# Edge counts of a graph layer in pairs of 16-wide strips, nine one-hots an instruction from doubled 16-bit keys

**Trace summary.** How to read it: one execution, slowest core, us unless ns; L and a number is a source line. 1 busy time by engine, 2 the same in 40 slices (tenths; PEclk the granted TensorE clock), 3 DMA queues, 4 the chain that set the end, 5 groups by cost and what they waited for, 6 DMA issues and landing times.

```text
span 930.5 us, 17335 instructions
## 1 busy us (share of the span) xinstructions
PE 837.2 (90%) x6283; PEld 687.9 (74%) x6340; DVE 647.0 (70%) x1256; ACT 414.1 (45%) x589; POOL 307.5 (33%) x294
## 2 busy tenths in 40 slices
PE   1668998999999999998279799999999999999994
PEld 1445887777777777787278688888988889888892
DVE  6999546655666666687889686687666786666840
ACT  1542322334344435213158465556545566455630
POOL 2001101000000000232138777786867754343421
PEclk9987999999999999997579899999999999999998
DMA  4000020011111100544189897977777987778410
GB/s 133 1 1 1 1 91 1 4 42 45 45 45 45 44 1 0 181 157 139 54 301 384 308 307 271 322 266 249 252 238 292 308 256 258 259 244 305 143 39 19
DMA packets 74068, 140.78 MB, mean 151 GB/s; under 512 B 8330, under 2 KB 12758, under 8 KB 74036
## 3 DMA queue, kind: packets, MB, share of 16 engines
q1 hardware_dynamic: 66980, 119.85, 37.9%
q0 software_dynamic: 7056, 20.51, 6.6%
HBM read 130.03 MB, written 12.54 MB: 153 GB/s over the span
## 4 chain that ended last, share of the span: by engine, by line
PE 61%; DVE 14%; issue 10%; POOL 7%; DMA 6%; ACT 1%; POOLq 1%; SPq 0%; DVEq 0%; ACTq 0%
PE ps L1446 8%; PE ps L1333 7%; PE ps L1322 7%; DVE slots L853 5%; PE ps L1453 5%; PE ps L1451 5%; PE ps L1241 5%; DMA out<-new_sum,idx_sum 5%; PE ps L1379 5%; PE ps L1319 4%; PE ps L1336 3%; PE ps L1468 3%; PE ps L1469 3%; PE ps L1472 3%; DVE oh_lo L801 3%
## 5 line engine op out<-in xcount | busy, mean ns | idle before, releaser
L1024 DVE TENSOR_TENSOR w_l<-raw,w_r 128x2048 bf16<-128x2048 f32 x96 | 217.6, 2281 | 0.3 <-ACT w_r L670 0.3
L670 ACT ACTIVATE w_r<-raw 128x2048 fp32r<-128x2048 f32 x96 | 181.3, 1907 | 0.3 <-DMA raw<-in_L_ffn_wo 0.3
L1446 PE MATMUL ps<-xT_r,w_r 128*128 128x224 f32 x1024 | 148.4, 288 | 12.4 <-DVE h_f L1147 8.0
L1451 PE MATMUL ps<-xT_l,w_r 128*128 128x0 bf16 x1024 | 156.1, 232 | 0.0
L1453 PE MATMUL ps<-xT_r,w_l 128*128 128x0 bf16 x1024 | 154.9, 233 | 0.0
L1446 PEld LDWEIGHTS ps<-xT_r,w_r 128*128 128x128 f32 x1024 | 127.3, 194 | 11.1 <-DVE h_f L1147 8.7
L462 POOL TENSOR_TENSOR pow_out<-pow_in,minus_half 128x9 f32<-128x9 f32 (+1 forms) x11 | 18.7, 1698 | 264.6 <-DVE pow_in L1004 261.4
L1468 PE MATMUL ps<-w_r,hT_r 128*128 128x512 f32 x232 | 101.4, 437 | 0.2 <-DVE hT_l L1153 0.2
L1451 PEld LDWEIGHTS ps<-xT_l,w_r 128*128 128x128 bf16 x1024 | 96.9, 98 | 3.1
L1453 PEld LDWEIGHTS ps<-xT_r,w_l 128*128 128x128 bf16 x1024 | 97.8, 97 | 0.1
L1469 PE MATMUL ps<-w_r,hT_l 128*128 128x512 f32 x232 | 91.3, 394 | 0.0
(11 more groups left out here) (267 smaller groups left out, 1616.1 us busy)
## 6 DMA issues: line engine op xcount, KB each, us to landing
raw<-in_L_ffn_w SPq DMA_DIRECT2D x64, 1024.0 KB, 6.6
raw<-in_L_ffn_wo SPq DMA_DIRECT2D x32, 1024.0 KB, 6.0
raw<-in_L_gnn_W SPq DMA_DIRECT2D x16, 512.0 KB, 4.0
x_in<-in_x SPq DMA_DIRECT2D x1, 2304.0 KB
x_re<-in_x SPq DMA_DIRECT2D x9, 256.0 KB, 3.0
xn_rows<-xn SPq DMA_DIRECT2D x9, 256.0 KB, 2.1
out<-xt SPq DMA_DIRECT2D x9, 256.0 KB
grow<-xn_rows,idx_now POOLq DMA_INDIRECT x34, 6.2
```

Of the source, the lines that this page charges most:

```text
L670: s.activation(w_r[:, m, half, :], raw[piece][:, :], ACT.Copy).then_inc(rounded[piece], 1)
L1024: V.tensor_tensor(w_l[:, m, half, :], raw[piece][:, :], w_r[:, m, half, :].bitcast(F32), ALU.subtract).then_inc(rested[piece], 1)
L1446: T.matmul(into(j), w_r[:, mat, half, lo:lo + P], xT_r[:, k, :], start=j == 0 and k == 0, stop=False)
L1451: T.matmul(into(j).shape_from_register(wide), w_top[:, mat, half, 2 * lo + 1:2 * (lo + P):2], xT_l[:, k, :].shape_from_register(wide), sta ...
```

**Starting point.**

| what | value |
|---|---|
| time, median of 3 runs | 932.23 us (931.11 to 935.39) |
| profiled execution: its own time / its span | 932.24 us / 930.5 us |
| PE, VectorE, ScalarE busy | 90%, 70%, 45% of the span |
| mean granted TensorE clock | 0.956 of full speed |
| first matmul of the aggregation | 98.42 us from the span's start |
| 13 to 37 us: PE / VectorE / ScalarE busy, granted clock | 10.18 / 22.73 / 11.03 us of 24, 1.00 |
| 50 to 60 us: the same | 6.93 / 10.00 / 3.53 us of 10, 0.66 |
| 60 to 70 us: the same | 6.30 / 10.00 / 5.84 us of 10, 0.98 |
| aggregation, 100 to 130 us: the same | 30.00 / 15.56 / 8.53 us of 30, 1.00 |

**Reference program.**

```python
x = x + gnn(layernorm(x), src, dst, W1, b1, W2, b2)
x = x + moe(layernorm(x), wg, w0, w1, wo)        # 16 experts, top 2

def conv(x, W, b):                               # used twice in gnn, relu between
    msgs = x[src] * (dinv[src] * dinv[dst])[:, None]
    return segment_sum(msgs, dst, num_segments=n) @ W + b
# dinv = 1/sqrt(number of edges with this dst, plus the loop)
```

**Patch.** The 40 windows of 32 destinations become 40 pairs of two 16-wide strips. A pair has nine one-hots of 160 columns: the tiles 0, 1, 2, 3 for the first strip and 1, 2, 3, 4, 5 for the second. All nine are made by one tensor_tensor comparison, whose second input is the keys, each stored twice side by side in 16 bits; eight low one-hots are also made by one instruction. TensorE does three matmuls of 320 columns and three of 160 in place of six of 320. Positions and keys are worked out in 16-bit, and whether the edges fit is found by counting the keys that were captured. Three pairs and the first 24 low tiles are made ahead of the branch. ScalarE no longer centres x; VectorE makes the centred, scaled x (`make_xs`) after the loop, and ScalarE rounds it.

```diff
-    W = 32
-    NW = NP // W
-    U = 6
+    W = 16
+    PAIR = 2 * W
+    NV = NP // W
+    NW = NP // PAIR
+    U = 4
     SETS = 4
-    EC = ET + U
+    BATCH = 8
+    SPAN = 6
+    SLOT_TILE = (0, 1, 1, 2, 2, 3, 3, 4, 5)
+    K = len(SLOT_TILE)
...
             def low_tiles(begin, end):
-                for j in range(begin, min(end, ET)):
-                    V.tensor_scalar(oh_lo[:, j, :], iota_h[:, 0:P], lo_c[:, j:j + 1], None, ALU.is_equal)
-
+                for j in range(begin, min(end, ET), BATCH):
+                    V.tensor_tensor(oh_lo[:, j:j + BATCH, :].rearrange("p j (n o) -> p j n o", o=2),
+                                    iota_h[:, 0:P].rearrange("p (n o) -> p n o", o=2).unsqueeze(1).broadcast_to([P, BATCH, P // 2, 2]),
+                                    twice(lo_c[:, j:j + BATCH, :], P), ALU.is_equal)
+
+            def one_hots(into, keys):
+                n = keys.shape[1]
+                return V.tensor_tensor(into.rearrange("p j (n o) -> p j n o", o=2),
+                                       iota_h[:, :].rearrange("p (n o) -> p n o", o=2).unsqueeze(1).broadcast_to([P, n, HW // 2, 2]),
+                                       twice(keys, HW), ALU.is_equal)
+
+            def pair_one_hots(w):
+                one_hots(slots[:, w % SETS, :, :], kw[:, w * K:(w + 1) * K, :]).then_inc(oh_ready, 1)
+
+            low_tiles(0, LEAD)
             v.wait_ge(selected, 1)
...
+            then(V.tensor_copy(kw[:, :, :], ps[:, 2, 0:NW * K].unsqueeze(2).broadcast_to([P, NW * K, 2])))
+            pair_one_hots(0)
+            then(V.tensor_scalar(fits[:, 0, :], kw[:, :, 0], HW + 0.5, None, ALU.is_lt))
+            V.scalar_tensor_tensor(fits[:, 1, :], kw[:, :, 0], 0.5, fits[:, 0, :], ALU.is_gt, ALU.mult).then_inc(fits_ready, 1)
...
+            for w in range(2, AHEAD):
+                pair_one_hots(w)
...
+            def make_xs(t):
+                q = next(q for q, (a, b) in enumerate(CHUNK_TILES) if a <= t < b)
+                v.wait_ge(scl_ready, q + 1)
+                if t >= 2:
+                    v.wait_ge(xs_ready, t - 1)
+                V.tensor_scalar(xs_f[:, t % 2, :], x_in[:, t, :], ln_neg[:, t:t + 1], scl[:, t:t + 1], ALU.add,
+                                ALU.mult).then_inc(xs_made, 1)
+
             def split_xs(t):
                 v.wait_ge(xs_round, t + 1)
-                V.scalar_tensor_tensor(xs_l[:, t, :], x_in[:, t, :], scl[:, t:t + 1], xs_r[:, t, :].bitcast(F32), ALU.mult,
-                                       ALU.subtract).then_inc(xs_ready, 1)
+                V.tensor_tensor(xs_l[:, t, :], xs_f[:, t % 2, :], xs_r[:, t, :].bitcast(F32), ALU.subtract).then_inc(xs_ready, 1)
 
             with v.If(is_uneven == 0):
-                for w in range(NW):
-                    low_tiles(LEAD + (w - 1) * PACE if w else 0, LEAD + w * PACE)
+                for w in range(AHEAD, NW):
+                    if w % 2 == 0 or w == AHEAD:
+                        low_tiles(LEAD + (w // 2 - 1) * BATCH, LEAD + w // 2 * BATCH)
                     if w >= SETS:
                         v.wait_ge(c_built, w - SETS + 1)
-                    for i in range(U):
-                        last = V.tensor_scalar(slots[:, w % SETS, i, :], iota_h[:, :], kw[:, w * U + i:w * U + i + 1], None,
-                                               ALU.is_equal)
-                    last.then_inc(oh_ready, 1)
+                    pair_one_hots(w)
...
-            v.wait_ge(scl_ready, 1)
+            make_xs(0)
+            make_xs(1)
             split_xs(0)
             take_degrees(1)
+            make_xs(2)
             split_xs(1)
             copy_degrees(2)
+            make_xs(3)
             split_xs(2)
             make_scl(1)
...
                     pe.wait_ge(oh_ready, w + 1)
-                    for i in range(U):
-                        T.matmul(into, oh_lo[:, bass.ds(firsts[w % FETCH] + i, 1), :].rearrange("p o n -> p (o n)"),
-                                        slots[:, w % SETS, i, :], start=i == 0, stop=False)
-                    T.matmul(into[:, hi * W:(hi + 1) * W], ident_h[:, :], ident_h[:, lo:lo + W],
-                             start=False, stop=True).then_inc(c_built, 1)
+                    for i in (1, 2, 3):
+                        T.matmul(both, low(i), hot(2 * i - 1, 2), start=i == 1, stop=False)
+                    T.matmul(both[:, 0:HW], low(0), hot(0), start=False, stop=False)
+                    for i in (4, 5):
+                        T.matmul(both[:, HW:2 * HW], low(i), hot(i + 3), start=False, stop=False)
+                    hi, lo = divmod(w * PAIR, P)
+                    T.matmul(both.rearrange("p (b m) -> p b m", b=2)[:, :, hi * W:(hi + 1) * W], ident_h[:, :],
+                             ident_h[:, lo:lo + PAIR].rearrange("p (b n) -> p b n", b=2), start=False, stop=True).then_inc(c_built, 1)
```

On ScalarE, `centre` is gone, `square` takes the mean as its bias, and all ten roundings of x stand behind the loop:

```diff
             def round_xs(t):
-                q = next(q for q, (a, b) in enumerate(CHUNK_TILES) if a <= t < b)
-                act.wait_ge(scl_ready, q + 1)
-                s.activation(xs_r[:, t, :], x_in[:, t, :], ACT.Copy, scale=scl[:, t:t + 1]).then_inc(xs_round, 1)
+                act.wait_ge(xs_made, t + 1)
+                s.activation(xs_r[:, t, :], xs_f[:, t % 2, :], ACT.Copy).then_inc(xs_round, 1)
...
-                    elif w >= NW - EARLY:
-                        round_xs(w - (NW - EARLY))
-
-            for t in range(EARLY, NT):
+                    elif w <= 2 * NT - EARLY:
+                        square(w - (NT - EARLY + 1))
+
+            for t in range(NT):
                 round_xs(t)
```

More of the change, by code:

```diff
@@ L117, in gnn_moe_kernel @@
-        hi_i = at("hi_i", 80224, [P, 2, P], I32)
+        slots = at("slots", 51200, [P, SETS, K, HW], F16)
+        xs_f = at("xs_f", 62720, [P, 2, D])
+        iota_h = at("iota_h", 66816, [P, HW], F16)
+        slot_base = at("slot_base", 67136, [1, NW, K], F16)
+        sel = at("sel", 67872, [P, 2, NW, K], F16)
+        kw = at("kw", 69312, [P, NW * K, 2], F16)
+        fits = at("fits", 70752, [P, 2, NW * K], F16)
+        ident_h = at("ident_h", 72192, [P, P], F16)
+        below = at("below", 72448, [P, 2, NW], F16)
@@ new lines, in gnn_moe_kernel @@
+        pos = at("pos", 72608, [P, 2, NW], F16)
+        wlo = at("wlo", 72768, [P, NW])
+        woff = at("woff", 72928, [P, NV])
+        tile_of = at("tile_of", 73248, [P, K], F16)
+        jcol = at("jcol", 73280, [P, 2])
+        tops_of = at("tops_of", 73312, [P, 2])
+        rows_f = at("rows_f", 73344, [1, 2, NW])
+        limit = at("limit", 73664, [1, NW])
+        lo_c = at("lo_c", 73824, [P, EC, 2], F16)
+        key_c = at("key_c", 74528, [P, EC])
+        kw_any = at("kw_any", 75232, [P, U, 2], F16)
@@ L247, in gnn_moe_kernel @@
         any_ready, any_free = sem("any_ready"), sem("any_free")
-        ln_summed, ln_negated, ln_centred, ln_squared = (sem(n) for n in ("ln_summed", "ln_negated", "ln_centred", "ln_squared"))
+        ln_summed, ln_negated, ln_squared = (sem(n) for n in ("ln_summed", "ln_negated", "ln_squared"))
+        xs_made = sem("xs_made")
         c_built, ct_done = sem("c_built"), sem("ct_done")
@@ L415, in _ @@
             g.memset(erow[:, :, :], NO_NODE).then_inc(edge_pad, 1)
[L417 to L423, removed]
+            g.iota(wlo[:, :], pattern=[[PAIR, NW]], base=0, channel_multiplier=0,
+                   allow_small_or_imprecise_dtypes=True).then_inc(consts, 1)
@@ L424, in _ @@
             g.memset(ones_h[:, :], 1.0).then_inc(consts, 1)
[L425 removed]
+            g.iota(jcol[:, :], pattern=[[P, 2]], base=0, channel_multiplier=1,
                    allow_small_or_imprecise_dtypes=True).then_inc(consts, 1)
[L428 removed]
+            g.memset(ident_h[:, :], 0.0).then_inc(consts, 1)
+            pool.wait_ge(consts, 4)
+            g.affine_select(out=ident_h[:, :], in_=ident_h[:, :], compare_op=ALU.not_equal, fill=1.0, base=0,
+                            pattern=[[-1, P]], channel_multiplier=1).then_inc(consts, 1)
@@ new lines, in _ @@
+            g.iota(iota_h[:, :], pattern=[[1, HW]], base=1, channel_multiplier=0,
+                   allow_small_or_imprecise_dtypes=True).then_inc(consts, 1)
+            for slot, tile in enumerate(SLOT_TILE):
+                g.memset(tile_of[:, slot:slot + 1], float(tile)).then_inc(consts, 1)
+            for first, step, n, second in ((0, 1, 1, 0), (1, 2, 3, 0), (2, 2, 3, 1), (7, 1, 2, 1)):
+                g.iota(slot_base[0:1, :, first:first + step * (n - 1) + 1:step], pattern=[[-2 * SPREAD, NW], [0, n]],
+                       base=-second * SPREAD, channel_multiplier=0, allow_small_or_imprecise_dtypes=True).then_inc(consts, 1)
@@ L590, in _ @@
             with act.If(is_uneven == 1):
-                with act.Fori(0, NW) as w:
+                with act.Fori(0, NV) as w:
                     act.wait_ge(any_built, w + 1)
@@ L764, in _ @@
             for q in range(2):
-                V.tensor_reduce(spans[:, 0, q:q + 1], erow[:, 2 + q, :], AX_X, ALU.min)
```

(84 more changed lines are left out.)

164 lines of the change are left out of this document (69 added, 95 removed).

**Effect.** Change in run time: -2.7%.

| what | before | after |
|---|---|---|
| time, median of 4 runs | 931.75 us (931.11 to 935.39) | 908.44 us (902.14 to 911.61) |
| ratio after / before | | 0.9734, 95% interval 0.9675 to 0.9792 |
| profiled execution: its own time / its span | 932.24 / 930.5 us | 911.61 / 909.8 us |
| TensorE's first window or pair | 22.88 us | 22.59 us |
| first matmul of the aggregation | 98.42 us | 70.97 us |

The kernel became 23.3 us faster (931.75 - 908.44). The profiled execution after is the slowest of four, so its stages are best compared one by one. The aggregation starts 98.42 - 70.97 = 27.45 us earlier; at the first expert 26.1 us are left, and at the end 20.7 us (930.5 - 909.8).

The account below looks back on a forecast made before the run. The prediction took VectorE to bound the edge-count loop. About 35 us less there and some 3 us given back made 932 - 35 + 3 = 900 us; it predicted 901 us, range 892 to 917.

Parts of the forecast that it names:

- The rate of the doubled keys: VectorE's one-hots in the edge-count loop: 0.52 ns an element, half the 32-bit price; 0.81 us a pair, 0.59 us eight low tiles.
- the way to slower that the prediction named: VectorE's one-hots: broadcast keys go at 1.03 ns an element, a pair costs 1.54 us, kernel near 941 us; slower 0.07.
- The sum of the loop: Edge-count loop: VectorE's one-hots 45 us plus 3.5 us of degree work, from about 13 us on, ending near 62 us.
- TensorE stays just below VectorE: Edge-count loop: TensorE, at 0.84 us a pair plus degrees, stays just below VectorE's time.
- The sag of TensorE's clock: Edge-count loop: if the clock sags, TensorE's pair takes up to 1.7 us and the gain shrinks by up to 15 us.
- The strips: VectorE's one-hots: a quarter of the elements saved, 1440 a pair instead of 1920.
- The give-back at the loop's end: After the edge-count loop: scaled x is no longer prepared inside it, which gives back 2 to 4 us.

**Why the prediction was right.**

The kernel before the change was held up by VectorE, which was busy 24.0 of 24 us in the middle of the counting loop (37 to 61 us). The main cause of the gain is that one two-input comparison of 1440 16-bit elements replaced six one-register comparisons of 320: VectorE's cost fell from 1.92 us a window to 1.12 us a pair. With nine one-register instructions a pair put back and all else kept, the kernel took 932.5 us, as before the change, and the aggregation began at 96.2 instead of 71.0 us. With the fused comparisons as the only change to the kernel before, it took 917.27 us. The rest of the gain came with the other parts of the change, which without the fused comparison brought nothing: reads of TensorE that are no longer bounds-checked, and strips of 16, whose share no run isolates.

The prediction forecast 901 us, between 892 and 917, and 908.44 us were measured. That it lies within the range owes something to luck. The prediction did not count the bounds check that the change takes away, and with the check left in the kernel took 922.05 us, outside the range. Its sum had VectorE done 35 us earlier and 3 us given back, 32 us in all; the gain was 23.3 us. In the profiled execution VectorE was done with the loop 28.4 us earlier (67.8, not 96.2 us), 2.4 us were given back, and 5.4 us went in the expert stage, for which the prediction had nothing.

**The rate of the doubled keys: right.** The prediction took half the 32-bit price an element: 0.81 us for a pair and 0.59 us for eight low tiles. The trace has 0.82 and 0.60 us from one instruction to the next. The fixed 0.06 us an instruction in that sum came from no row; the measured 0.82 us leaves 0.07 for it. With each key read once, with a step of 0, instead of as two copies side by side, the same instruction took 1645 instead of 898 ns, and the kernel 936.7 us: the way to slower that the prediction named, keys read at the 32-bit rate (941 us), is real, and the doubling is what avoids it. The Trainium skill, "VectorE: DVE Perf Modes", section "Mode 2×_1P — pack two bf16 into one 32-bit read", asks for 16-bit types with a step of one; the two kernels agree with it.

**The sum of the loop: 6 us too good.** The prediction added up VectorE's work, 48.5 us from about 13 us on, and let the loop end near 62 us. VectorE's last pair ended at 67.8 us. The work was as forecast: 54.9 us from the first pair at 12.9 us, of which 6.7 us were waits and 48.2 us work. The term that was mis-sized is these waits, taken as nothing: VectorE stood 4.45 us because TensorE began its first pair only at 22.6 us, and 1.85 us for a power operation on GpSimd. TensorE's late start was in the trace of before too (22.88 us, behind 10.4 us for which the profile shows no releaser), where VectorE was too slow to be held by it. With the general path and its branches removed from TensorE's program it began at 18.66 us, and the aggregation 3.8 us earlier. The Trainium skill, "Runtime: NRT & Kernel Launch", section "Instruction fetch mechanics", says that a taken branch to code outside the fetched pages waits for a fetch; that run agrees in direction, with 3.9 us beside it; whether the 3.9 us is such a fetch was not shown.

**TensorE stays just below VectorE: right, for a reason that the prediction didn't know.** It took TensorE's 0.84 us a window from a stretch without stalls, and took it for a pair too, which measured 0.65 us. The sag of TensorE's clock that it feared, with a pair of up to 1.7 us, did not come: the granted clock was 1.00 from 37 to 61 us. In the kernel before TensorE also stood 2.85 us at every eighth window, at the bounds-checked read of the edge-tile numbers; the change takes the check away. With the check put back, all else kept, the aggregation began at 86.9 instead of 71.0 us and the kernel took 922.05 us. The check taken away alone, in the kernel before, gave 934.46 us, no gain, since VectorE had no slack. So the check is worth 15.9 us of the earlier start, but only beside the fused comparison and the strips: with fused windows of 32, taking it away moved the start from 86.7 to 82.8 us and the time not at all (917.27 and 918.12 us). Shown by pairs of kernels: nothing of the change 98.4 us, only the check away 98.2, the whole change with the check left in 86.9, the whole change 71.0.

**The strips: their share is not isolated.** The prediction counted a quarter fewer one-hot elements as a saving. With checked reads, windows of 32 with the fused comparison started the aggregation at 86.7 us, and strips with it at 86.9: no difference, TensorE was in the way. With unchecked reads the fused windows gave 82.8 us against 71.0 with strips and the rest of the change. Waits on the way are not the difference: VectorE waited 4.4 us in the former, a power operation of 10.67 us on GpSimd included, and 6.5 us in the latter. VectorE's period is 1.40 us against 1.12, 11 us over 40 pairs, and fits; but the set-up differs as well, and no run has the strips as its only difference.

**The give-back at the loop's end: right in size.** The prediction had 2 to 4 us, for scaled x prepared after the loop. From VectorE's last pair to the first matmul of the aggregation there were 3.1 us, where the kernel before had 2.2 us from its last window (96.2 to 98.4 us), and the aggregation took 1.5 us longer: 2.4 us together. With the variances handed over earlier and the first two pieces prepared in the loop, the aggregation began 2.6 us earlier, which includes the 1.85 us wait for GpSimd, and its stage took 51.1 us, as before the change.

**After the loop.** The aggregation began 27.45 us earlier. Of these, 1.5 went in the aggregation (52.6 us against 51.1), whose first matmuls ran at a granted clock of 0.66 (70 to 75 us) where before they ran at full speed; 5.4 went in the expert stage (450.1 us from its first expert matmul to the last 32-bit down-projection matmul, against 444.7). There VectorE waits for an accumulated row that comes back by DMA, and TensorE for VectorE. In the profiled execution after, there was a second such long wait, and the granted clock was 0.89 from 506 to 536 us, where the kernel before had 1.00 in the same part of its stage (532 to 562 us). The waits of 20 us of the kernel after (516 to 536 us), then those of the kernel before at the same place (542 to 562 us):

```profile
DVE new_sum L1188 <- DMA part_sum<-out,idx_sum: 7.9, 1, 7.9
...
PE ps L1470 <- DVE h_f L1163: 4.7, 1, 4.7
```

```profile
DVE new_sum L1172 <- DMA part_sum<-out,idx_sum: 3.9, 1, 3.9
...
PE ps L1446 <- DVE h_f L1147: 0.7, 1, 0.7
```

The instructions there are the same in both kernels, and the stage took 443.4 to 450.1 us over the ten traces. The spread of the kernel after, 902.14 to 911.61 us, is of this size. That it is this wait that spreads it is likely, not shown; why it falls out differently is open.

**What to carry to other kernels.**

When one engine is 100% busy in a loop, list the stalls of its partners before making it faster: they may cost nothing now and be the next bound (here 0 us with the old one-hots, 15.9 us with the new), and a stall that returns every n-th turn points at whatever the program does every n turns. Where many small comparisons against keys are the cost, one two-input instruction over all of them can pay; here it did only with the keys read as adjacent 16-bit pairs, which storing each key twice allows. Look at what the other engines do while the larger instructions run: small work of GpSimd beside them took up to 11 times as long, so it is best handed over early.

**What the runs showed of the hardware.**

- **GpSimd beside two-input VectorE instructions.** The same power operations took 1.28 us (128 x 4) and 1.97 us (128 x 10) in the kernel before, and 1.40 and 2.34 us with nine one-register instructions a pair. Beside the two-input comparisons they took from 1.09 us up to 5.39 us (kernel after, 128 x 10), 10.67 us (fused windows, unchecked reads, 128 x 4) and 14.2 us (keys not doubled, 128 x 4). Each of the three longest ended 0.9 to 1.8 us after VectorE had come to stand (60.03 and 61.84 us, 67.67 and 68.60 us, 83.97 and 84.88 us). But VectorE stood there because it waited for this work of GpSimd, so the order in time does not prove that its stopping let the operation end. The short ones (1.36 us in the kernel after, too) show that the length is also a matter of how the two fall together. The Trainium skill, "GPSIMD Engine Reference", section "1. Specifications", says that GpSimd shares its interfaces to SBUF with VectorE and contends with instructions that have two SBUF inputs; these runs agree in part, not in every place, with up to 11 times the time in the kernel before.
- **A bounds-checked register read on TensorE** of eight values stood it still for 2.1 to 3.0 us. In the new loop the granted clock was 0.66 to 0.92 in the stretches around such stalls, 1.00 without them. At half clock (0.50 from 37 to 39 us) a pair took 38.24 - 37.01 = 1.23 us where it takes 0.65. In the loop before the change the clock was low with the check or without (0.79 and 0.82 from 37 to 61 us).
- **Code that a branch jumps over**, with the branches, cost TensorE 3.9 us once (22.59 against 18.66 us).
